# Cosine attention: contexts in three tiles instead of four, and products of the identity at the stage borders

**Profile.** One profiled execution on the slowest core, in us unless ns is written; L12 is line 12 of the kernel. 1 busy time (PEld: TensorE's weight loads), 2 busy tenths in 40 slices (PEclk: granted clock), 3 DMA queues, 4 the chain that ended last, 5 costly groups with the idle time before them and its releaser, 6 DMA issues.

```text
span 1989.9 us, 48540 instructions; the slowest of 8 cores (1976.7 to 1989.9 us)
## 1 busy us (share of the span) xinstructions
PE 1861.5 (94%) x19766; PEld 1447.7 (73%) x19766; DVE 1307.6 (66%) x3588; ACT 1110.2 (56%) x1660; POOL 631.0 (32%) x650
## 2 busy tenths in 40 slices
PE   6999999969999999699999999999999697879999
PEld 3666666648888888577777777777777545667798
DVE  3677777655666664576677677777776487856653
ACT  2555555534444443477777777777777483424421
POOL 3222222104454554422333333333332203734300
PEclk9999999979999999899999999999999897989899
DMA  7000000015554443000000000000000000021000
GB/s 209 10 9 12 9 9 9 3 37 119 105 109 89 87 98 74 10 8 5 5 5 5 5 5 5 5 5 5 5 2 1 22 0 26 2 107 63 2 7 6
DMA packets 33028, 64.58 MB, mean 32 GB/s; under 512 B 5465, under 2 KB 10184, under 8 KB 32296
## 3 DMA queue, kind: packets, MB, share of 16 engines
q1 hardware_dynamic: 31712, 61.11, 12.7%
q10 hardware_dynamic: 1096, 0.37, 0.1%
HBM read 60.39 MB, written 1.08 MB: 31 GB/s over the span
## 4 chain that ended last, share of the span: by engine, by line
PE 65%; DVE 6%; issue 3%; ACT 2%; POOL 2%; DMA 1%; DVEq 0%; SPq 0%; POOLq 0%; ACTq 0%
PE psum L1100 7%; PE psum L1599 6%; PE psum L1551 5%; PE psum L1553 4%; PE psum L1552 4%; PE psum L1078 3%; PE psum L1080 3%; PE psum L1565 3%; PE psum L1079 3%; PE psum L1580 3%; PE psum L1625 3%; PE psum L2424 3%; PE psum L1589 3%; PE psum L2178 3%; PE psum L1632 3%
## 5 line engine op out<-in xcount | busy, mean ns | idle before, releaser
L1856 POOL TENSOR_TENSOR sb_arena<-sb_arena 128x1024 f32<-128x1024 f32 x64 | 122.0, 1906 | 440.8 <-DVE sb_arena L1940 440.8
L1183 POOL TENSOR_TENSOR sb_arena<-sb_arena 128x512 f32<-128x512 f32 x128 | 165.2, 1300 | 175.1 <-DVE sb_arena L1297 121.2
L1928 DVE TENSOR_REDUCE sb_arena<-sb_arena 77x16 f32<-77x1024 f32 (+1 forms) x128 | 154.2, 1205 | 70.0 <-ACT sb_arena L1717 49.7
L1297 DVE TENSOR_TENSOR sb_arena<-sb_arena,psum 128x512 f32<-128x512 f32 x144 | 97.5, 685 | 142.4 <-PE psum L1080 91.0
L1551 PE MATMUL psum<-sb_rounded 128*77 128x512 f32 (+1 forms) x384 | 182.3, 475 | 3.9 <-DVE sb_rounded L1921 3.9
L540 ACT ACTIVATE sb_arena<-psum 77x1024 f32<-77x1024 f32 x128 | 131.0, 1024 | 92.4 <-PE psum L427 92.4
L1156 ACT ACTIVATE sb_arena<-psum 128x512 f32<-128x512 f32 x144 | 86.1, 598 | 167.7 <-PE psum L1080 164.5
L1100 PEld LDWEIGHTS psum<-sb_f_down,sb_arena 128*128 128x128 f32 x1152 | 150.0, 192 | 16.9 <-POOL sb_arena L1183 6.2
L1100 PE MATMUL psum<-sb_f_down,sb_arena 128*128 128x128 f32 x1152 | 152.9, 276 | 2.7 <-POOL sb_arena L1183 2.6
L235 POOL TENSOR_TENSOR sb_ln_ve<-sb_ln_mom,sb_eps 128x4 f32<-128x4 f32 x72 | 20.3, 282 | 421.7 <-DVE sb_ln_mom L229 421.6
L1552 PE MATMUL psum<-sb_rounded 128*77 128x512 f32 (+1 forms) x384 | 151.9, 396 | 0.0
(11 more groups left out here) (318 smaller groups left out, 4483.5 us busy)
## 6 DMA issues: line engine op xcount, KB each, us to landing
sb_arena<-f_spread SPq DMA_DIRECT2D x32, 1024.0 KB
sb_arena<-in_ctx_T_dram SPq DMA_DIRECT2D x16, 154.0 KB, 2.2
sb_arena<-in_ctx_tok_dram SPq DMA_DIRECT2D x16, 154.0 KB
sb_x<-in_x_dram SPq DMA_DIRECT2D x2, 1216.0 KB, 18.0
sb_x_wide<-f_spread SPq DMA_DIRECT2D x4, 512.0 KB, 5.8
sb_arena<-f_spread SPq DMA_DIRECT2D x4, 512.0 KB, 7.5
sb_x_wide<-in_f_w_dram SPq DMA_DIRECT2D x1, 2048.0 KB, 12.4
sb_x<-in_f_w_dram SPq DMA_DIRECT2D x4, 512.0 KB, 6.4
```

Source lines behind the costliest of these rows:

```text
L1183: pool.tensor_tensor(f.h[c % f.ring], f.prod[c % 2], f.spread[g.u][:, c, :], ALU.mult).then_inc(s["h"], 1)
L1856: pool.tensor_tensor(q, q, f.inv[1].unsqueeze(2).broadcast_to([P, HEADS, f.hd]), ALU.mult).then_inc(s["qn"], 1)
L1928: dve.tensor_reduce(f.ss[j][0:n], f.sq[j][0:n].rearrange("p (h d) -> p h d", h=HEADS), AX, ALU.add).then_inc(s["ss" + e], 1)
```

**Starting point.**

| what | before |
|---|---|
| median of 3 runs | 1991.92 us (1991.71 to 2187.4) |
| the profiled execution's own time | 1991.69 us |
| its span, slowest core | 1989.9 us |
| granted TensorE clock, 8 cores | 0.969 to 0.972 |
| TensorE busy (matmul) | 1861.5 us, 94% |
| VectorE busy | 1307.6 us, 66% |
| ScalarE busy | 1110.2 us, 56% |
| GpSimd busy | 631.0 us, 32% |
| TensorE's share of the chain that ended last | 65% |
| HBM read | 60.39 MB |

**Reference program.**

```
Qn = layernorm(Q, ln1_g, ln1_b)            # Q: layernorm(x), 64 x 128 x 128
Kn = Vn = layernorm(ctx, ln1_g, ln1_b)     # 64 x 77 x 128
q = split_heads(Qn @ wq)                   # 16 heads x 64
k = split_heads(Kn @ wk)
v = split_heads(Vn @ wv)
qn = q / max(norm(q), 1e-12)               # norms per token and head
kn = k / max(norm(k), 1e-12)
attn = einsum('bhqd,bhkd->bhqk', qn, kn)
out = einsum('bhqk,bhkd->bhqd', attn, v)
x2 = Q + out @ wo + bo
h = gelu(layernorm(x2, ln2_g, ln2_b) @ w1 + b1)
result = x2 + h @ w2 + b2
```

**Modification.** The four contexts of a group, 4 x 77 = 308 tokens, are laid into three tiles of 128 columns: sequence 0 in tile 0 and sequence 2 in tile 2 as a whole (77 tokens from column 0), the first 32 tokens of sequences 1 and 3 at the end (96 to 127) of tiles 0 and 2, and their other 45 tokens in tile 1, from columns 0 and 64. Keys and values are projected by tile, three times a group and not four; columns 77 to 95 and the like are zero. `key_value` forms a piece for each tile that a sequence touches, the second in the second bank of the slot, and for sequences 1 and 3 VectorE's reduction over the two banks (`add_pieces`) stands in place of ScalarE's copy. At sequence 2 no tile is projected. The values and keys of a group's three tiles have buffers of their own.

Apart from that, a helper `idle` gives TensorE a number of 128 x 128 products of the identity whose results nobody reads, at ten places: ahead of ffn0, in its preparation and in its first group (40, 20 for each of two groups, 18 products), ahead of xattn1, before its first projection and before its last MLP (64, 28, 36), twice in ffn1 (20, 16), at the start of attn2 (30) and in ffn2 (26). The three products per turn that attention had before stay as they are and go through the same helper.

```diff
         return k.psum[:, b, :]
+
+    def idle(k, pe, b, n):
+
+        for _ in range(n):
+            pe.matmul(k.bank(b)[:, 0:P], k.ident[:], k.ident[:], start=True, stop=True)
...
         wait(pe, s["pT"], 2 * n - 1)
-        for _ in range(a.IDLE):
-            pe.matmul(k.bank(a.PT[0])[:, 0:P], k.ident[:], k.ident[:], start=True, stop=True)
+        k.idle(pe, a.PT[0], a.IDLE)
...
         def body(g, has_prev, has_next):
             for c in range(CH):
                 f.pe_up(pe, g, c)
+                if c == 2 and not has_prev:
+                    k.idle(pe, f.Y, 18)
...
 
+        k.idle(pe, f.G[0], 40)
         k.begin(pe, w.stage)
         k.weights_in(pe, w.stage)
         pe.wait_ge(k.s_prep, k.prepared(w.stage))
         for g in (k.first(w.stage), k.first(w.stage).next()):
             for step in range(3):
+                if step == 2:
+                    k.idle(pe, f.G[0], 20)
                 f.pe_prepare(pe, g, step)
...
     SLOT = (0, 2, 4)
     O, MISC = 6, 7
-
-    def __init__(f, k):
+    TILES, CUT = 3, 32
+    COLUMNS = (0, 2 * P, P)
...
-        f.kc, f.vs, f.qn = k.two(n, parts=S), k.two(n, parts=S), k.two(n)
+        f.kc, f.vs, f.qn = k.two(n) + [f.spare[:, 0:n]], [k.cut(n) for _ in range(f.TILES)], k.two(n)
...
+    def made(f, g, b, has_next):
+
+        if b == T - 1:
+            return [(g.next(), 0)] if has_next else []
+        return [(g, b + 1)] if b + 1 < f.TILES else []
+
+    def tiles(f, g, b, has_next):
+
+        return f.TILES * g.n + (min(b + 2, f.TILES) if b < T - 1 else f.TILES + has_next)
+
+    def given_up(f, g, i):
+
+        return g.n * T if i > 0 else (g.n - 1) * T + 2
...
+    def wide_and_rest(f, v):
+
+        return (v[:, 0:2 * P].rearrange("p (h c) -> p h c", h=2), v[:, 2 * P:].rearrange("p (h c) -> p h c", h=2))
...
-                parts, own = f.c_parts[g.u], slice(b * S, (b + 1) * S)
+                parts, own = f.c_parts[g.u], slice(f.COLUMNS[b], f.COLUMNS[b] + P)
                 if what == "k":
-                    wait(pe, s["kc"], m)
+                    wait(pe, s["kc"], n)
                     wait(pe, s["ms"], m - 1)
-                    w, out, done = 1, f.slot(0, S), s["k"]
+                    w, out, done = 1, f.slot(0), s["k"]
                 else:
-                    wait(pe, s["vs"], m)
+                    wait(pe, s["vs"], n)
                     wait(pe, s["qts"], m - 1)
-                    w, out, done = 2, f.slot(2, S), s["v"]
...
         def key_value(g, b):
             m = g.n * T + b
-            pe.wait_ge(s["kc"], m + 1)
-            pe.wait_ge(s["vs"], m + 1)
+            needed = g.n * f.TILES + min(b + 1, f.TILES)
+            pe.wait_ge(s["kc"], needed)
+            pe.wait_ge(s["vs"], needed)
             pe.wait_ge(s["qc"], m + 1)
             for i in range(HALF):
-                for rows in range(2):
-                    h = rows * HALF + i
-                    c = slice(h * f.hd, (h + 1) * f.hd)
-                    last = pe.matmul(f.slot(1)[rows * f.hd:(rows + 1) * f.hd, i * f.hd:(i + 1) * f.hd],
-                                     f.vs[b % 2][:, c], f.kc[b % 2][:, c], start=True, stop=True)
+                for piece, (n, r0, r1) in enumerate(f.PIECES[b]):
+                    for rows in range(2):
+                        h = rows * HALF + i
+                        c = slice(h * f.hd, (h + 1) * f.hd)
+                        at = piece * 512 + i * f.hd
+                        last = pe.matmul(f.slot(1)[rows * f.hd:(rows + 1) * f.hd, at:at + f.hd],
+                                         f.vs[n][r0:r1, c], f.kc[n][r0:r1, c], start=True, stop=True)
             last.then_inc(s["at"], 1)
...
                 more = b < T - 1 or has_next
-                if more:
-                    project(*ahead, "k")
+                for tile in f.made(g, b, has_next):
+                    project(*tile, "k")
                 if b > 0:
                     attend(g, b - 1)
                 elif has_prev:
...
                 key_value(g, b)
                 if b == 2 and has_prev:
                     mlp(g.prev(), 4)
-                if more:
-                    project(*ahead, "v")
+                for tile in f.made(g, b, has_next):
+                    project(*tile, "v")
                 if b == 1 and has_prev:
                     mlp(g.prev(), 0)
                 if b == 2 and has_next:
                     context(g.next())
-                through_wo(g, b, more)
+                through_wo(g, b, has_next)
...
+        k.idle(pe, f.SLOT[0], 64)
...
+        k.idle(pe, f.SLOT[0], 28)
...
+            k.idle(pe, f.SLOT[0], 36)
...
-            act.activation(f.cnT[g.u], misc[:, 0:T * S], ACT.Identity, bias=f.bias1[:],
+            wide, rest = f.wide_and_rest(f.cnT[g.u])
+            even, odd = (misc[:, 0:T * S].rearrange("p (h t s) -> p h t s", h=2, t=2)[:, :, t, :] for t in range(2))
+            act.activation(wide[:, :, 0:S], even, ACT.Identity, bias=f.bias1[:], scale=f.gain1[:])
+            act.activation(wide[:, :, P - f.CUT:], odd[:, :, 0:f.CUT], ACT.Identity, bias=f.bias1[:], scale=f.gain1[:])
+            act.activation(rest[:, :, 0:S - f.CUT], odd[:, :, f.CUT:], ACT.Identity, bias=f.bias1[:],
                            scale=f.gain1[:]).then_inc(s["cnT"], 1)
...
+        def add_pieces(g, b):
+
             m = g.n * T + b
+            dve.wait_ge(s["at"], m + 1)
+            wait(dve, s["mm"], m - 1)
+            dve.tensor_reduce(f.atb[b % 2].rearrange("p a b -> p (a b)"), f.slot(1).rearrange("p (i n) -> p n i", i=2), AX,
+                              ALU.add).then_inc(s["atb"], 1)
...
                 more = b < T - 1 or has_next
-                if more:
-                    squares(*ahead, "k")
-                    keys(*ahead)
-                key_value(g, b)
-                if more:
-                    norms(*ahead, "k")
+                for tile in f.made(g, b, has_next):
+                    squares(*tile, "k")
+                    keys(*tile)
+                    if b % 2 == 1:
+                        norms(*tile, "k")
+                if b % 2 == 0:
+                    key_value(g, b)
+                    for tile in f.made(g, b, has_next):
+                        norms(*tile, "k")
                 if b in (1, 2) and has_prev:
                     mlp(g.prev(), 0 if b == 1 else 4)
...
                 more = b < T - 1 or has_next
-                if more:
-                    square_sums(*ahead, "k")
+                for tile in f.made(g, b, has_next):
+                    square_sums(*tile, "k")
                 if b == 3 and has_next:
                     parts(g.next(), "q")
                 if b == 1 and g.n > 2:
                     f.quant.largest_turned(dve, g.back(3))
-                if more:
-                    inverse_norms(*ahead, "k")
-                    values(*ahead)
+                for tile in f.made(g, b, has_next):
+                    inverse_norms(*tile, "k")
+                if b % 2 == 1:
+                    add_pieces(g, b)
+                for tile in f.made(g, b, has_next):
+                    values(*tile)
                 if b == 0 and has_prev:
...
         for g in (k.last(f.stage).prev(), k.last(f.stage)):
+            if g.u == 1:
+                k.idle(pe, f.Y[1], 20)
             k.ln_transpose(pe, g, k.order_f1(g.n), f.xn, f.TURN[g.u])
         everywhere(0, s["max_x"], s["all_x"])
         pe.wait_ge(s["win"], 1)
         k.over_groups(f.stage, lambda g, has_prev, has_next: up(g))
+        k.idle(pe, f.Y[1], 16)
         everywhere(1, s["max_h"], s["all_h"])
...
         pe.wait_ge(s["kT"], w2.G0 + 1)
+        k.idle(pe, a.SC[0], 30)
         a.pe_turn_x(pe, w2, A)
...
             f.pe_up(pe, A, c)
+            if c == 2:
+                k.idle(pe, f.Y, 26)
             f.pe_down(pe, A, c - 2)
...
```

More of the change, by code:

```diff
@@ L1449, with __init__ @@
     O, MISC = 6, 7
-    def __init__(f, k):
+    TILES, CUT = 3, 32
+    COLUMNS = (0, 2 * P, P)
+    PIECES = (((0, 0, S),), ((0, P - CUT, P), (1, 0, S - CUT)), ((2, 0, S),), ((2, P - CUT, P), (1, P // 2, P // 2 + S - CUT)))
+    def __init__(f, k, spare):
         A = k.A
-        f.k, f.stage = k, "xattn1"
+        f.k, f.stage, f.spare = k, "xattn1", spare
         f.inner = A["x1_wq"].shape[1]
@@ L1476, in buffers @@
         n = f.inner
-        f.cx, f.cn, f.cnT = k.two(T, P, parts=S), k.cut(T, P, parts=S), k.two(T * S)
+        f.cx, f.cn, f.cnT = k.two(T, P, parts=S), k.cut(T, P, parts=S), k.two(f.TILES * P)
         f.cstats, f.cmom, f.cve, f.crstd = (k.two(T, 6, parts=S), k.two(T, 2, parts=S), k.two(T, parts=S), k.two(T, parts=S))
@@ L1483, in buffers @@
         f.w_parts = [k.cut_rounded(3 * n) for _ in range(2)]
-        f.c_parts, f.q_parts = ([[k.cut_rounded(cols) for _ in range(2)] for _ in range(2)] for cols in (T * S, TILE))
+        f.c_parts, f.q_parts = ([[k.cut_rounded(cols) for _ in range(2)] for _ in range(2)] for cols in (f.TILES * P, TILE))
```

(89 more changed lines are left out.)

**Outcome.** Slower: a run takes 7.8% more time than it did.

The changed kernel takes 2142.07 us (median of 4 runs, 2141.12 to 2163.32) against 1992.13 us: a ratio of 1.0776, with a 95% interval of 1.0709 to 1.0843. It is slower by nearly 8%. The experiments ran on another chip, where the kernel before had a median of 1993.66 us beside the first four of them and 2006.98 us beside the last two (one piece only, and no identity products). In some runs the cores of one die show a lower granted clock and a longer time; medians here are over all runs, ratios leave those runs out.

What follows compares the result with a forecast made beforehand. TensorE was taken to bound the cosine-attention stage, which gains 49 - 35 - 8 = 6 us, while the borders gain 10 us. The sum was 1992 - 6 - 10 = 1976 us, range 1950 to 1996 us.

Steps and rivals of the forecast that it cites:

- TensorE is the limit of the stage, so its queue counts: Cosine-attention stage: TensorE busy 599.16 of 600 us, so only what shortens its queue shortens the time.
- Two projections fewer save 49 us: Cosine-attention stage: one key and one value projection fewer per group, 1.54 us each over 16 groups, 49 us saved.
- Twice the products at 34 ns each give back 35 us: Key-value products of two split sequences per group double; 34 ns spacing taken as an issue limit, 35 us lost.
- The clock stays at 1.00 inside the stage: Cosine-attention stage: granted clock read as 1.00 before the change; no term given for a fall there.
- New waits cost 0.5 us a group, 8 us: Cosine-attention stage: third sequence's uncovered ScalarE copies and VectorE's adding of pieces cost 0.5 us a group, 8 us.
- The borders gain 10 us: 18 from the clock, 8 lost to overruns: Stage borders: identity products hold 2.4 GHz, saving 18 us; outlasting the waits costs 8 us; 10 us gained.
- The strongest rival of the prediction: Whole kernel: border overruns paid in full, about 20 us, little clock gain, waits eat the stage's gain; 2008 us, no separate chance.

Runs made afterwards that it cites:

- one piece only: The changed kernel with the two key-value loops exchanged and each split sequence's first piece (first 32 tokens) left out; 2027.18 us, one run.
- no identity products: The changed kernel with the two key-value loops exchanged and the ten calls of identity products taken out; 2036.8 us, ratio 1.0179.

**Why the prediction was wrong.**

The main cause of the outcome is the order of the split products. The change made them alternate, every 4 records (two products of two records each), between contractions over 32 rows and over 45 rows. Each such change costs TensorE 0.14 us, so a split sequence's 64 records took 4.3 us on average for 2.2 us without the alternation; and these slow products took the granted clock with them, from 1.00 to 0.93 in the stage. With the two loops exchanged, so that all products of a sequence's first piece stand ahead of those of its second, and nothing else, the kernel went from 2142.1 to 2052.8 us (on another chip), and the stage from 902 to 793 us: 67 us of it in the products, some 42 us in rows of work that was not edited, mostly from the clock. Still alternating, but with both pieces over the same 77 rows or both over 32 rows, it took 2049.3 and 2048.4 us. Half of the cores of the kernel with the loops exchanged lost another 20 us to a stretch at a granted clock of 0.81 behind the stage; the others ended at 2016 to 2027 us.

The steps of the prediction, one by one:

- *TensorE is the limit of the stage, so its queue counts.* True of the change: it is busy for 873 of 902 us, and what it lost set the time. It stopped being true once the products were quick: with a split sequence's first piece left out as well (34 us less for TensorE) the stage took 790 us for 793, and the wait for VectorE's reduction grew from 7.9 to 38.3 us.
- *Two projections fewer save 49 us.* The mechanism and the size were right: 32 projections fewer at the 1.47 to 1.54 us that one took before are 47 to 49 us. From one start to the next, with the waits behind them, the projections took 264.9 us for 307.9 with the clock at 1.00, 43 us less; in the change itself, at the lower clock, only 17 us less.
- *Twice the products at 34 ns each give back 35 us.* This is the step that failed. I took the spacing of 34 ns for a limit of issue that holds whatever the rows. It held for products of one shape in a row (105.0 us for 70.0, so 35 us, with the loops exchanged). In the order of the change all key-value products took 172.5 us, 102.5 us more than before. Nor is 34 ns a limit of issue: with 32 rows in both pieces, on separate partitions, 64 records took 1.09 us, 17 ns each.
- *The clock stays at 1.00 inside the stage.* It was never said, but the sum rested on it; the clock entered only at the borders. The stage had 123 us at 1.2 GHz on core 1, against 16 us before.
- *New waits cost 0.5 us a group, 8 us.* The term was far too small. With the loops exchanged the profile lists 31 us of waits at four places of the stage, 2 us a group, where the kernel before waits for no more than 4 us at the same places: 11.6 us ahead of turning the next contexts, which by the code wait until ScalarE has emptied the bank that they share with the MLP (the profile names no releaser); 9.2 us for ScalarE's turned contexts, 2.5 us for its copy of the queries, and 7.9 us for VectorE's reduction. Why the first two grew is argued and not tested: at the third sequence nothing is projected any more that would cover them, and the turned contexts are written in three copies for one.
- *The borders gain 10 us: 18 from the clock, 8 lost to overruns.* The price of one product was right, 0.23 us for the 0.25 forecast, and so was the overrun of some 6 us at the start of the stage. What failed was the gain. The identity products alone made the kernel 12 us slower (ratio 1.006, with 1.0004 as the lower end), although the time at 1.2 GHz on core 1 fell from 117 to 45 us. The loss lies ahead of the cosine stage, which starts 10 us or more later on every core. In the stage 16 us at 1.2 GHz went and it stayed at 765 us, and the stages behind it stayed at 403 to 408 us on cores 0 to 3. A likely reason, argued and not tested, is that much of the time at the lower clock was waiting for other engines, which doesn't get shorter with TensorE's clock.

With the sizes now known the three tiles were a loss even without the alternation: with the loops exchanged the projections' row falls by 43 us, the products add 35, the row of the MLP 31 and the other rows 5, which comes to a stage of 793 us for 765. Without identity products, too, that kernel was slower than before, by a ratio of 1.0179 (1.0099 to 1.0259).

The strongest rival of the prediction put a slower end at 2008 us, by overruns and waits. Both were real, and with both, and without the alternation, the kernel stands at 2053 us, some 20 us of it behind the stage at the clock of 0.81; what the alternation added, 109 us of the stage, was in no branch of the prediction.

**What to carry to other kernels.**

When small products are packed into parts of TensorE's array, put all of one row shape together: what counts is how often the shape changes, not how many shapes there are. Read small products by the distance of their starts, not by their mean length, and ask of any new stretch of thin work whether the clock will survive it. A product saved on TensorE is worth something only until the next engine's queue sets the pace; a step put into that queue counts from where it stands there, not from when its input is ready. Work done to hold the clock up is paid in full where it outlasts the wait that it fills, as 14.3 us of it did in a wait of 8.5 us; in none of these runs did it pay.

**What the runs showed of the hardware.**

- A change between products over 32 and over 45 rows cost about 0.14 us (0.26 us for a run of 4 records against 0.12 us), while changes of PSUM bank, of source tile and of partitions at equal shape cost nothing that the timeline shows.
- Products over 32 rows on separate partitions run beside each other: 64 records in 1.09 us, against 2.15 us for the same number over 32 and then over 45 rows.
- The granted clock fell to 0.50 while TensorE's busy share was 1.00 in every window around the split sequence that was read: the share of the profile is no sign that the clock holds. What stood ahead of the fall were products with a change of shape every 4 records. In how far the clock's fall needs the changes of shape, and not just any thin work of that length, no run separates. The Trainium skill, in "TensorE: Matmul & The Clock Gate", section Part 1: The HAM clock gate, tells of two levels, 1.2 and 2.4 GHz, set by how busy TensorE has been; the two levels agree with the 0.50 and 1.00 here. Beside these the clock records hold 0.81, for some 150 us on four of eight cores of the kernel with the loops exchanged, which took 20 us longer.
- 128 records of the identity product (64 products) took 14.46 us, 0.23 us a product at a granted clock of 1.00.
